# Moving the stores of finished graphs from the queue engine to ScalarE

## The diff under test

The store leaves the queue engine's loop. It is issued by ScalarE right after the activation that writes the rows, behind a wait for that activation's own semaphore. The queue engine's last wait, for all stores, stays.

```diff
-            for m in range(B + 4):
+            for m in range(B):
...
-                if m >= 4:
-                    sp.wait_ge(y_set, m - 3)
-                    sp.dma_start(out_d[m - 4], y[:, m % 2, :]).then_inc(y_free[m % 2], 16)
                 load_ahead(m)
...
                 act.activation(y[:, g % 2, :], res2[:, g % 2, :] if g in LN2 else l1_bank(g)[:, :], ACT.Identity,
                                scale=rstd[:, (g + 1) % 2, 1:2],
                                bias=shift[:, (g + 1) % 2:(g + 1) % 2 + 1]).then_inc(y_set, 1)
+                act.wait_ge(y_set, g + 1)
+                act.dma_start(out_d[g], y[:, g % 2, :]).then_inc(y_free[g % 2], 16)
```

## The program it belongs to

```python
def L0(h, mask, W_lang, W_grav, W_V, W_O, gate_logit, log_sigma):
    z_l, z_g, v = h @ W_lang.T, h @ W_grav.T, h @ W_V.T
    zn  = z_l / max(norm(z_l), EPS)
    A_l = max(zn @ zn.T, 0) * not_eye
    d2  = max(sq + sq.T - 2 * z_g @ z_g.T, 0)          # sq: squared norms of z_g
    A_g = exp(-d2 / (2 * sigma**2)) * not_eye
    K   = w_l * rownorm(A_l * mask) + (1 - w_l) * rownorm(A_g * mask)
    return (K @ v) @ W_O.T
x = layernorm(x + L0(x, adj, ...))
x = layernorm(x + (adj * adj).T @ x + bias)            # per graph
```

## The kernel as it stood

| what | before |
|---|---|
| time, median of 3 | 1179.92 us (1179.33 to 1180.64) |
| profiled execution, its own time | 1180.6 us |
| profiled execution, span | 1178.7 us |
| TensorE (PE) busy | 1167.7 us, 99% |
| weight loads (PEld) busy | 993.4 us, 84% |
| VectorE (DVE) busy | 899.5 us, 76% |
| ScalarE (ACT) busy | 850.0 us, 72% |
| GpSimd (POOL) busy | 504.5 us, 43% |
| granted TensorE clock | 0.999 |
| stores of rows | 128 of 256 KB, median 3.2 us from issue to landing |

### Profiler output for the unedited kernel

One profiled execution on the slowest core, in us unless ns is written; L12 is line 12 of the kernel. 1 busy time (PEld: TensorE's weight loads), 2 busy tenths in 40 slices (PEclk: granted clock), 3 DMA queues, 4 the chain that ended last, 5 costly groups with the idle time before them and its releaser, 6 DMA issues.

```text
span 1178.7 us, 21731 instructions
## 1 busy us (share of the span) xinstructions
PE 1167.7 (99%) x6062; PEld 993.4 (84%) x6062; DVE 899.5 (76%) x3112; ACT 850.0 (72%) x1954; POOL 504.5 (43%) x1559
## 2 busy tenths in 40 slices
PE   9999999999999999999999999999999999999997
PEld 8888888888888888888888888888888888888885
DVE  5477777777777777787777777777777787777786
ACT  5467777777777777777777777776776776776767
POOL 0334444444444444444444444434434444434446
PEclk9999999999999999999999999999999999999999
DMA  5213223223223223223223223223223223223222
GB/s 191 82 58 111 88 90 115 88 94 111 88 93 111 89 92 113 88 92 113 89 90 114 88 90 110 93 89 114 89 89 116 89 88 116 88 88 114 81 80 71
DMA packets 77000, 114.79 MB, mean 97 GB/s; under 512 B 9552, under 2 KB 25552, under 8 KB 76880
## 3 DMA queue, kind: packets, MB, share of 16 engines
q1 hardware_dynamic: 76880, 113.41, 29.1%
HBM read 79.76 MB, written 33.62 MB: 96 GB/s over the span
## 4 chain that ended last, share of the span: by engine, by line
PE 97%; DMA 1%; SPq 1%; DVE 0%; POOL 0%; issue 0%; ACT 0%; POOLq 0%
PE v_ps L402 29%; PE hu_ps L388 20%; PE s_ps L442 15%; PE hu_ps L392 12%; PE kv_ps L431 7%; PE l_ps L458 7%; PE s_ps L422 2%; PE s_ps L477 1%; DMA xt<-xt_dram 1%; PE s_ps L402 0%; PE hu_ps L442 0%; PE s_ps L376 0%; SPq L297 0%; POOL rstd L1178 0%; PE setup_ps L388 0%
## 5 line engine op out<-in xcount | busy, mean ns | idle before, releaser
L402 PE MATMUL v_ps<-vo_w,ht 128*128 128x512 f32 x1512 | 376.8, 398 | 0.0
L402 PEld LDWEIGHTS v_ps<-vo_w,ht 128*128 128x128 f32 x1512 | 274.6, 188 | 52.2
L388 PE MATMUL hu_ps<-ht,u_hi 128*128 128x512 f32 x1016 | 274.4, 392 | 0.0
L388 PEld LDWEIGHTS hu_ps<-ht,u_hi 128*128 128x128 f32 x1016 | 182.9, 189 | 31.4
L442 PEld LDWEIGHTS s_ps<-hu,ht 128*128 128x128 f32 x1500 | 196.3, 191 | 9.7
L442 PE MATMUL s_ps<-hu,ht 128*128 128x256 f32 x1500 | 199.5, 283 | 0.0
L392 PE MATMUL hu_ps<-ht,u_lo 128*128 128x512 f32 x635 | 186.4, 391 | 0.0
L933 DVE SCALAR_TENSOR_TENSOR work<-kv_ps,xn 128x512 f32<-128x512 f32 x124 | 85.8, 692 | 128.9 <-PE kv_ps L431 128.9
L776 DVE TENSOR_TENSOR hu<-hu_ps,hu 128x512 fp32r<-128x512 f32 x254 | 173.1, 682 | 3.1 <-ACT hu L602 3.1
L626 ACT ACTIVATE hu<-hu_ps 128x512 fp32r<-128x512 f32 x248 | 147.8, 596 | 3.2 <-PE hu_ps L392 3.1
L685 ACT ACTIVATE w1s<-w1f,rstd 128x128 fp32r<-128x128 f32 x125 | 50.3, 402 | 131.3 <-POOL rstd L1118 131.2
(11 more groups left out here) (233 smaller groups left out, 1984.6 us busy)
## 6 DMA issues: line engine op xcount, KB each, us to landing
xt<-xt_dram SPq DMA_DIRECT2D x128, 256.0 KB, 3.7
xn<-x_dram SPq DMA_DIRECT2D x128, 256.0 KB, 3.9
out_dram<-rows SPq DMA_DIRECT2D x128, 256.0 KB, 3.2
norm_cols<-norm_scratch SPq DMA_DIRECT2D x124, 64.0 KB, 2.9
norm_scratch<-norm_turned SPq DMA_DIRECT2D x124, 0.5 KB
xt<-w_lang_dram SPq DMA_DIRECT2D x4, 256.0 KB, 3.5
work<-w_grav_dram SPq DMA_DIRECT2D x1, 1024.0 KB, 7.9
xn<-w_v_dram SPq DMA_DIRECT2D x1, 1024.0 KB, 10.2
```

Of the source, the lines that this page charges most:

```text
L388: pe.matmul(ps[:, :], u_hi[:, kind, d, c, :], ht[:, 0, (m // C) % 2, d, :, :], start=(d == 0), stop=False)
L402: mm = pe.matmul(v_bank(m)[:, :], ht[:, a, (m // GROUP) % 2, c, m % GROUP, :], vo_w[:, b, c, :], start=(c == 0 and (a, b) == VALUE_PASSES[0]),
```

## On the chip

Run time stayed within half a per cent, up by 0.45%.

With the change the kernel takes 1185.67 us (1183.49 to 1186.04, five runs) against 1179.92 us: a ratio of 1.0045, 95% interval 1.0033 to 1.0056. The medians differ by 5.75 us, and the measured one lies above the forecast range of 1179.3 to 1184.0 us. The profiled execution took 1185.08 us with a span of 1183.3 us, 4.6 us more than before; the granted TensorE clock is 0.998 against 0.999, so the clock is not the reason.

What follows compares the result with a forecast made beforehand. TensorE was taken to bound the kernel, holding 97% of the chain that ended last. With nothing lost in the steady loop and 0.8 us at the end, 1179.9 + 0.8 = 1180.7 us, between 1179.3 and 1184.0.

Steps and rivals of the forecast that it cites:

- costs only what ScalarE's lateness passes on to TensorE: Whole kernel: TensorE bounds it, so only ScalarE delay reaching TensorE counts; nothing TensorE waits for is removed; 0.8 us in the sum.
- Faster would need TensorE to wait on the queue: Whole kernel: a gain needs TensorE waiting on the queue engine, which no row shows; faster by over 0.2%: 3%.
- ScalarE's cost: After each 0.81 us pass on ScalarE: issue 0.43, lost overlap 0.13, wait 0.04; next pass about 0.6 us later.
- the loop absorbs it: Steady loop: idle time hides ScalarE's delay; in fourth graphs the copy is 0.15 us late against 0.6 us slack; TensorE loses nothing.
- The last graphs: At the end, two stores ahead of the centring make it and kmix 0.9 us late; VectorE, then TensorE wait; 0.8 us summed.
- The strongest way to slower: ScalarE issue of about 1 us makes p_down some 0.3 us late in 31 fourth graphs; about 1190 us.

## Afterwards

### Why the prediction was wrong

The main cause: the store's 256 KB, started 0.80 us ahead of the norm's broadcast (the 64 KB that bring the columns of a norm back over all partitions) where they used to start 0.37 us behind it, make that broadcast land late. VectorE then waits 39.4 us for the columns in place of 8.7 us, the aggregation on TensorE waits behind VectorE, and the steps of 14 graphs grow by 4.47 us together, where the whole span grew by 4.6 us. With the bytes of the store cut to a sixteenth, and ScalarE's wait and issue left in place, the kernel took 1180.16 us.

The step that failed was the sentence that the change "costs only what ScalarE's lateness passes on to TensorE". The prediction followed the engine that was given work and not the transfer that was given a new time. It priced an issue and never asked what else was in flight when the store now starts: the effect on other transfers stood at nothing in the sum, and measured 4.5 us in the steady steps. "Faster would need TensorE to wait on the queue" named the right resource and looked at one sign only: in the kernel before VectorE already waited 12 times for the columns, which showed that they come with little time to spare.

ScalarE's cost: forecast about 0.6 us per graph (0.43 us of issue, 0.13 us of lost overlap, 0.04 us of wait), measured 0.42 us in the loop. The issue took 0.34 us, and there was no overlap to lose: in the kernel before, the next copy started only as the pass of 0.81 us ended. In the last graphs, where the next activation had started 0.70 us after the start of a pass of 0.82 us, it now started 1.31 us after it, 0.61 us later as forecast. That the loop absorbs it was right: with the store placed later in ScalarE's program, the loop lost the 0.42 us wait and the kernel still took 1184.41 us; with the store cut to a sixteenth a wait of 0.36 us stayed and the time was that of before.

The last graphs: forecast 0.8 us lost (worked out as 0.9 us, and put into the sum as 0.8 us without a reason), measured 0.74 us between the last scores copy of the loop and the last pass. The mechanism is the forecast one: kmat, the matrix that TensorE turns next, came late, and TensorE's weight load waited 0.97 us for it in place of 0.21 us.

The strongest way to slower: forecast as an issue of about 1 us on ScalarE that makes p_down (ScalarE's copy of part of the scores, which TensorE turns) late in every fourth graph, with 1190 us. It did not come. The issue stayed at 0.34 us, and what TensorE waited for was the low part of the aggregation's weights, which VectorE forms behind its work on the norm's columns.

That a second queue is not needed for the loss was shown with the queue engine issuing the store ahead of the broadcast and ScalarE left alone: 1184.50 us. That order is not all was shown with ScalarE issuing the store 0.60 us behind the broadcast: 1183.16 us, about half of the loss by the ratios (1.0023 against 1.0045). What makes that half, the store in a queue of its own or the store together with the load of xn that now follows the broadcast sooner, stays open; with the store cut to a sixteenth that load alone did not make it. Nor did the store work alone: in twelve graphs the broadcast was already issued 0.4 to 1.0 us late in the kernel before, where it cost nothing, and five of these hold 2.70 of the 4.47 us. The Trainium skill says in "DMA: Bandwidth & Descriptors", section "Issuing engines are not separate DMA queues", that transfers started by different engines run on the same 16 DMA engines and interleave. The runs fit that, though none shows the engines that a transfer ran on: with whole stores on ScalarE's queue VectorE waited 29.0 to 54.6 us for the columns that came on the queue engine's queue, with stores of 16 KB 14.7 us.

### What to carry to other kernels

Before a transfer is moved, look at which small transfers with a waiting reader are in flight at its new time, and how much slack that reader has. A bulk store that stands behind such a transfer in one queue is not idle waiting: the order protects the small one, and handing the store to an engine that can issue it sooner takes that protection away. A few long landings count and not the median: here 0.82 us of slack hid most of the waits, and 14 of some 120 graphs made the loss. Look also for delays that the slack hides today: five of those 14 were graphs in which the small transfer was already issued late.

### What the runs showed of the hardware

A transfer issued by ScalarE did not wait for the activations ahead of it in the program. Placed behind the exp, it was issued at 607.81 us, ahead of the start of two activations before it in the order, at 607.88 and 608.04 us, and so in 118 of 120 steady graphs. The pass whose rows it stores had ended 0.42 us earlier. Placed behind the square, which itself waits for a mean, it came at 609.39 us, 0.01 us after that square began. The Trainium skill says in "Advanced Engine Details and Errata", section "Sequencer and Instruction Queues", that the sequencer pushes an engine's instructions into a queue and executes control instructions itself. It does not say there that the issue of a transfer is one; in these runs the issue behaves so, and its place in the program bounded its time only through the waits ahead of it.

The broadcast of 64 KB took 2.9 us by the median and 4.4 us at most in the old order of transfers, and 3.9 us by the median and 5.4 us at most with a 256 KB store started some 0.4 us ahead of it on another queue.
